# An edge and scan stage written out over its 14 chunks in place of an engine loop

## What was changed

The helper `chunks` no longer makes an engine loop; it calls the body 14 times, with the chunk's number known when the program is built. No engine takes its counts back between chunks any more, so the semaphores count on over the stage. On VectorE the wait for the last scan of a chunk, and the two signals behind it, move from the end of a chunk into step 0 of the next, behind its first product, where every other step has them.

```diff
-        def chunks(eng, body, turn):
-
-            body(0, True)
-            turn()
-            with eng.Fori(1, NCH) as i:
-                body(i, False)
-                turn()
+        def chunks(body):
+
+            for i in range(NCH):
+                body(i, i == 0)
...
-            chunks(sp, body, c.turn)
+            chunks(body)
...
-            def turn():
-                ch.restart()
-                c.turn()
-
...
             def body(i, first):
-                scanned = 0
                 for n in range(NS):
...
                     if n or not first:
-                        if n:
-                            ch.after(scanned)
-                            dve.sem_inc(da_f, 1)
+                        ch.after(scanned[0])
+                        dve.sem_inc(da_f, 1)
+                        if n == 0:
+                            dve.sem_inc(in_f, 1)
                         ch.after(dbx_at)
                         dve.sem_inc(bb_f, 1)
                         read((n - 1) % NS, first)
...
-                    scanned = ch.n
+                    scanned[0] = ch.n
                     if n == 1 and not first:
                         output()
-                ch.after(scanned)
-                dve.sem_inc(da_f, 1)
-                dve.sem_inc(in_f, 1)
-
-            def turn():
-                ch.restart()
-                c.turn()
-
-            chunks(dve, body, turn)
+            scanned = [0]
+            chunks(body)
+            ch.after(scanned[0])
+            dve.sem_inc(da_f, 1)
             read(NS - 1, False)
             output()
```

More of the change, by code:

```diff
@@ L1255, in body @@
                     gather(nxt)
-            chunks(pool, body, turn)
+            chunks(body)
             for s in range(RING):
@@ L1362, in _ @@
             c.turn()
-            chunks(pe, body, c.turn)
+            chunks(body)
             c.wait(hc_r)
@@ L1462, in _ @@
             turn()
-            chunks(act, body, turn)
+            chunks(body)
             leave(ET - GRP, GPC - 1, MIDDLE)
```

## The program it belongs to

```python
# edges: weighted sums of gathered rows, by target
e = leaky_relu(s_src[src] + s_tgt[tgt], 0.2)
exp_e = exp(e - max(e))
agg = segment_sum(proj[src] * attn[:, :, None], tgt, num_segments=n)
...
# scan over the sorted nodes, 256 channels x 16 states
def step(h, t):
    dA_t, dBx_t, C_t = t
    h = dA_t * h + dBx_t
    return (h, h @ C_t)
_, y = lax.scan(step, zeros((256, 16)), (dA, dBx, Cm))
y = y + xc * D_param
y = y * silu(z)
return y @ out_proj_w.T
```

## Baseline

| what | value |
|---|---|
| time, median of 3 runs | 3318.41 us (3310.62 to 3319.94) |
| time of the profiled execution | 3311.14 us |
| span of the profiled execution | 3309.4 us |
| VectorE (DVE) busy | 2296.6 us, 69%, 3322 instructions |
| TensorE (PE) busy | 2430.2 us, 73%, 10113 instructions |
| GpSimd (POOL) busy | 1847.4 us, 56% |
| ScalarE (ACT) busy | 1456.8 us, 44% |
| the scans (L1571) | 224, median 2022 ns, first start 740.0 us, last start 1996.2 us |
| the instruction queues q8 and q14 | 34 packets, 0.56 MB and 42 packets, 0.34 MB |

### Its profile

One profiled execution on the slowest core, in us unless ns is written; L12 is line 12 of the kernel. 1 busy time (PEld: TensorE's weight loads), 2 busy tenths in 40 slices (PEclk: granted clock), 3 DMA queues, 4 the chain that ended last, 5 costly groups with the idle time before them and its releaser, 6 DMA issues. The chain is left out here.

```text
span 3309.4 us, 37986 instructions
## 1 busy us (share of the span) xinstructions
PE 2430.2 (73%) x10113; PEld 1597.5 (48%) x10113; DVE 2296.6 (69%) x3322; ACT 1456.8 (44%) x3387; POOL 1847.4 (56%) x1620
## 2 busy tenths in 40 slices
PE   7875056728888888888888884689895699999532
PEld 6732023304444444444444442566664588888310
DVE  8777358859999999999999994798984000010466
ACT  2385045635656655565666662345442122322100
POOL 5497622237777777777777773656754211111463
PEclk9888577869999999999999997789886799999655
DMA  5361433456666666666766665223322566565452
GB/s 181 114 242 14 174 106 115 140 179 177 197 196 201 196 194 193 194 193 192 203 197 190 196 193 130 69 88 111 117 85 99 184 209 212 204 213 200 149 161 94
DMA packets 420662, 538.00 MB, mean 163 GB/s; under 512 B 142574, under 2 KB 361337, under 8 KB 409849
## 3 DMA queue, kind: packets, MB, share of 16 engines
q0 software_dynamic: 67152, 221.92, 22.2%
q1 hardware_dynamic: 206858, 167.31, 16.7%
q10 hardware_dynamic: 146576, 147.87, 13.8%
HBM read 305.39 MB, written 231.58 MB: 162 GB/s over the span
## 5 line engine op out<-in xcount | busy, mean ns | idle before, releaser
L1236 POOL DMA_INDIRECT run_pay<-table,run_ids x798 | 959.6, 1203 | 246.9 <-issue 224.4
L1314 PE MATMUL run_ep<-run_pay,run_mask 128*128 128x260 f32 x1568 | 449.9, 406 | 54.7 <-ACTq L1421 54.5
L1571 DVE TENSOR_TENSOR_SCAN run_hh<-run_da,run_dbx 128x898 f32<-128x898 f32 x224 | 453.3, 2024 | 0.0
L1420 ACT ACTIVATE run_ob<-run_ep 128x260 f32<-128x260 f32 x784 | 300.8, 384 | 313.1 <-PE run_ep L1314 274.2
L1304 PE MATMUL run_ys<-run_hc,k_ident 128*128 128x448 f32 x896 | 413.5, 591 | 1.8 <-DVE run_hc L1528 1.8
L1314 PEld LDWEIGHTS run_ep<-run_pay,run_mask 128*128 128x128 f32 x1568 | 285.4, 196 | 225.0 <-issue 147.9
L2404 DVE COPY exp_xT<-exp_tr 128x512 f32<-128x512 f32 x64 | 44.3, 692 | 465.3 <-PE exp_tr L2336 461.6
L1396 ACT ACTIVATE run_da<-run_dt,run_a_neg 128x448 f32 (+1 forms) x450 | 273.1, 654 | 0.0
L1528 DVE TENSOR_TENSOR run_hc<-run_hh,run_cc 128x896 f32<-128x896 f32 x224 | 242.7, 1084 | 16.5 <-PE run_cc L1277 2.7
L1520 DVE TENSOR_TENSOR run_pay<-run_pay,run_wp 128x1792 f32<-128x1792 f32 x112 | 225.7, 2015 | 35.8 <-ACT run_pay L1402 35.8
L1304 PEld LDWEIGHTS run_ys<-run_hc,k_ident 128*128 128x128 f32 x896 | 188.6, 211 | 118.7 <-issue 107.2
(11 more groups left out here) (398 smaller groups left out, 4583.6 us busy)
## 6 DMA issues: line engine op xcount, KB each, us to landing
agg_d<-run_ob ACTq DMA_DIRECT2D x112, 910.0 KB, 4.8
disp_d<-prj_zero SPq DMA_DIRECT2D x16, 1024.0 KB
exp_xt<-disp_d SPq DMA_DIRECT2D x64, 256.0 KB, 6.7
eout_d<-exp_yo ACTq DMA_DIRECT2D x64, 256.0 KB, 2.2
dtu_d<-min_dtu SPq DMA_DIRECT2D x15, 896.0 KB, 3.6
run_pay<-table,run_ids POOLq DMA_INDIRECT x798
szq_d<-min_szq SPq DMA_DIRECT2D x14, 896.0 KB, 4.6
run_szq<-szq_d SPq DMA_DIRECT2D x14, 896.0 KB, 5.8
```

What stands on the lines that cost most here:

```text
L1236: pool.indirect_dma_start(pay[:, g % RING, k, :], None, A["table"], bass.IndirectOffsetOnAxis(ids[:, g % GPC, k:k + 1], 0)).then_inc(gat[g ...
L1314: pe.matmul(ep[:, k % EB, 0:ROW], mask[:, g % 2, k, :], pay[:, g % RING, k, :], start=True, stop=True).then_inc(ep_r, 1)
L1420: ch.step(act.activation(ob[:, g % 2, k, :], ep[:, k % EB, 0:ROW], ACT.Copy))
L1571: ch.mark(dve.tensor_tensor_scan(hh[:, q, :, :].rearrange("p a t -> p (a t)"), da[:, q, :, :].rearrange("p a t -> p (a t)"), dbx[:, q, :, ...
```

## A guess before measuring

The prediction took VectorE to bound the stage where the change acts. Removing 2.0 us of its idle time at each of 13 chunk edges saves 26 us, from 3318 to 3292 us, range 3278 to 3314.

## Measured

New time over old: 0.9925, so faster.

With the stage written out the kernel takes 3290.18 us (median of 6 runs, 3284.65 to 3295.53), against 3315.09 us before (6 runs, 3310.62 to 3319.94). The ratio is 0.9925, 95% interval 0.9911 to 0.9938: 24.9 us less. The profiled execution took 3290.35 us, with a span of 3288.6 us.

What follows compares the result with a forecast made beforehand.

Steps and rivals of the forecast that it cites:

- What bounds the stage: One chunk's stretch: VectorE sets the pace, busy 84.44 of 90 us; its idle time, about 5.5 us a chunk, can be won.
- the other engines' loop work: Loops on the engines other than VectorE: these have slack, so their saved loop work is worth nothing.
- The size of the gap: VectorE's idle time at chunk edges: (22.2 + 1.9) / 12 = 2.0 us an edge, 26 us for 13 edges.
- No other wait that would end at the same place.: VectorE at the chunk edge, written out: work independent of the scan follows at once, and no other wait replaces the idle time.
- What the gap is made of: VectorE's 1.85 us idle before a new chunk's scores: it waits for its own scan, takes counters back and branches.
- The rival: code that has to be fetched: VectorE in 13 added chunks: 5 us fetch stalls add 65 us against 26 saved, giving 3357 us; chance of slower 0.12.
- The weights' wait: Inside chunks, VectorE's wait for ScalarE's weights stays, 34.7 us in 39 waits, neither removed nor clearly lengthened.

## Looking back

### Why the prediction was right, and which terms were off

The main cause: VectorE paces this stage, and in the loop it stood still at each of the 13 chunk edges. Written out, the edge, from the last scan of a chunk to the first of the next, fell from 6.62 to 4.47 us. With VectorE alone written out, and the other four engines still looping, the kernel took 3290.73 us, the same as the whole change (3290.18). With the other four written out and VectorE looping it took 3317.01 us, ratio 0.9996 [0.9983, 1.0009] to before.

**What bounds the stage.** I named VectorE by its busy time in one chunk's stretch, 84.44 of 90 us. That held: removing its idle time moved the end, and the other engines' loop work was worth nothing that the times show, as forecast.

**The size of the gap.** I took 2.0 us an edge from the list of VectorE's waits (22.2 + 1.9 us over 12 edges) and 26 us for 13. The edges gave 85.67 - 58.09 = 27.6 us. The term was a little small: where VectorE doesn't wait for its own scan, the next record begins before the scan's ends (1083.83 against 1083.90 us at one edge), so an edge loses 2.15 us and not only its idle 2.0. The first edge, which has fewer counters and no branch back before it, gave less: 6.13 - 4.47 = 1.66 us.

**"No other wait that would end at the same place."** I saw no wait that would take the place of the gap. At the edge this was right, but it left out the insides of the chunks, from a chunk's first scan to its last. They grew by 3.4 us, from 1170.5 to 1173.9. VectorE's waits there for ScalarE and TensorE account for 2.4 us of that (38.5 to 40.9): the product now waits for TensorE (2.1 us in 10 waits), the read-out waits 1.6 us longer for it, and the waits for ScalarE fell by 1.3. The two misses partly cancel: 27.6 - 3.4 = 24.2 us between the first and the last scan, 24.9 us in the medians. So the forecast of 26 us is as close as it is partly by luck.

**What the gap is made of.** I bundled VectorE's wait for its own scan, the counters (its semaphore counts, taken back at the end of each chunk) and the branch. With the wait alone put back into the written-out kernel the edge was 4.89 us; with the counters taken back as well it was 5.93; in the loop it is 6.62. Put back in this order, the wait costs 0.42, the counters 1.04, and the branch with the work on registers (addresses, and the count that the scores wait for) 0.69 us an edge. No run separates the branch from the registers. The first edge gives a hint: it is entered without a branch back and took 6.13 us in the loop (scans at 819.83 and 825.96), against 5.75 with wait and counters, so 0.38 us is there without that branch, 0.16 of it idle time before the product; entering the loop may have a cost of its own. These are prices at the edge, not of the whole time: the kernel with wait and counters had edges 19.5 us longer than the change, but ran only 10 us longer (3300.36), as VectorE's waits inside the chunks were 32.5 us and not 40.9. The wait alone isn't resolved in time (3295.51, ratio 0.9905 to 0.9945 beside 0.9911 to 0.9938).

The Trainium skill, page "VectorE: DVE Perf Modes", section "The DRAIN you can't avoid", says that in a chain of copies a semaphore after each costs nothing extra. For another pair, the scan and the scores behind it, the trace shows a cost: with the wait for the scan put back, VectorE stood idle for 0.32 us before the scores, and without it not at all. The measurement decides for this pair.

**The rival: code that has to be fetched.** I priced a stall of VectorE of 5 us in each of the 13 added chunks at 65 us. Nothing of it came. The instruction queues moved 151 packets and 1.73 MB in place of 76 and 0.90 MB, and VectorE's waits in the stage hold no line with "issue", time in which it waited for nothing that the profile shows. The Trainium skill, page "Runtime: NRT & Kernel Launch", section "Instruction fetch mechanics", says that straight code is streamed ahead in blocks and the cost is mostly hidden; the trace agrees.

**The weights' wait.** I said that VectorE's wait for ScalarE's weights would stay. It did: 34.7 us in 39 waits before, 33.4 us in 39 after.

### What to carry to other kernels

Price an engine loop first on the engine that paces the stage: there its end (the wait for the engine's own last instruction, the counters and the branch) stood in the timeline as a gap that no other engine explains, and the number of edges between passes times that gap is the gain to hope for. On the engines with slack it was worth nothing here, and writing the one engine out was enough. Then look inside the passes too: here longer waits and a little more took back 3.4 of the 27.6 us that the edges gave.

### What the runs showed of the hardware

Taking a semaphore count back is not free where VectorE paces the stage. With the loop written out but VectorE's wait and counters kept at the end of each chunk, there were 11 counts to take back at an edge, and they made it 1.04 us longer; that is about 0.09 us each, an estimate from these two numbers. The first chunk has two fewer, and its edge was 0.18 us shorter (5.75 against 5.93 us). In the same kernel two of the 13 edges took 6.28 us, with the idle time put down to "issue" and not to a counter; what that was is open, and a late fetch of code is not ruled out there.
